# Packed words that carry their own number, written-out panel loops and a third gather buffer in a sparse graph kernel

**Profile.** The page is one execution under the profiler, slowest core; times in us unless marked ns, Lnnn a source line. Parts: engine busy times, 40 slices in busy tenths (PEclk is TensorE's granted clock), DMA queues, the critical chain, the costliest instruction groups (busy, mean ns, idle before and its releaser), DMA issues.

```text
span 403.7 us, 8147 instructions
## 1 busy us (share of the span) xinstructions
PE 220.3 (55%) x2580; PEld 187.6 (46%) x2586; DVE 244.2 (61%) x1233; ACT 118.5 (29%) x349; POOL 168.7 (42%) x180
## 2 busy tenths in 40 slices
PE   7922123255591843906705718878058695868740
PEld 3922112255491843906705608555036573647530
DVE  2010734869889899897598897774814453555330
ACT  3610121040413513505214424413511332332302
POOL 0000004728138074281570481730077777777700
PEclk9975555555585685775855857978668889896965
DMA  6999999999999999999710110300012333323210
GB/s 180 396 426 412 395 413 414 395 420 412 424 414 411 417 413 377 384 417 397 257 35 0 48 41 28 81 9 26 27 45 54 77 81 80 72 55 80 78 34 30
DMA packets 22298, 88.34 MB, mean 219 GB/s; under 512 B 4082, under 2 KB 8691, under 8 KB 14068
## 3 DMA queue, kind: packets, MB, share of 16 engines
q1 hardware_dynamic: 11700, 71.73, 44.1%
q0 software_dynamic: 4608, 9.74, 9.5%
q10 hardware_dynamic: 5952, 6.42, 4.5%
HBM read 81.46 MB, written 6.42 MB: 218 GB/s over the span
## 4 chain that ended last, share of the span: by engine, by line
DMA 28%; DVE 21%; issue 14%; POOL 14%; PE 11%; ACT 4%; SPq 4%; DVEq 1%; POOLq 0%; ACTq 0%
DMA s_ring<-adj_cols 23%; POOL s_gathered L350 13%; DMA s_gathered<-scaled_rows,s_idx 5%; DVE s_where L752 3%; SPq L323 2%; PE s_ps_att L493 2%; DVE s_top L748 2%; PE s_ps_att L551 2%; DVE s_spread L839 1%; ACT s_words_sb L588 1%; PE s_ps_words L424 1%; PE s_ps_shift L481 1%; DVE s_stats L995 1%; PE s_ps_slot L435 1%; DVE s_att L977 1%
## 5 line engine op out<-in xcount | busy, mean ns | idle before, releaser
L350 POOL DMA_INDIRECT s_gathered<-table_rows,s_idx x72 | 71.8, 997 | 165.6 <-PE s_ps_att L493 73.5
L350 POOL DMA_INDIRECT s_gathered<-scaled_rows,s_idx x72 | 69.3, 963 | 48.9 <-DMA scaled_rows<-s_scaled 27.2
L391 PE MATMUL s_ps_words<-s_pack_w,s_ring 128*128 128x8 bf16 x1024 | 33.5, 173 | 52.3 <-DMA s_ring<-adj_cols 52.0
L391 PEld LDWEIGHTS s_ps_words<-s_pack_w,s_ring 128*128 128x128 bf16 x1024 | 30.6, 103 | 54.7 <-DMA s_ring<-adj_cols 54.1
L551 PE MATMUL s_ps_att<-s_select,s_gathered 128*128 128x256 f32 (+1 forms) x144 | 32.5, 376 | 19.1 <-DMA s_gathered<-scaled_rows,s_idx 19.0
L551 PEld LDWEIGHTS s_ps_att<-s_select,s_gathered 128*128 128x128 f32 x144 | 25.9, 206 | 27.8 <-DMA s_gathered<-scaled_rows,s_idx 24.8
L493 PE MATMUL s_ps_att<-s_gathered,s_select 128*128 128x132 f32 x240 | 38.3, 332 | 1.0 <-DVE s_gathered L947 1.0
L493 PEld LDWEIGHTS s_ps_att<-s_gathered,s_select 128*128 128x128 f32 x240 | 36.8, 242 | 2.0 <-DVE s_gathered L947 2.0
L435 PE MATMUL s_ps_slot<-s_by_slot,s_select 128*128 128x64 f32 x240 | 32.1, 299 | 2.6 <-POOL s_select L311 2.6
L748 DVE MAX8 s_top<-s_words_sb 128x8 f32<-128x128 f32 x64 | 13.2, 278 | 33.2 <-ACT s_words_sb L588 27.4
L435 PEld LDWEIGHTS s_ps_slot<-s_by_slot,s_select 128*128 128x128 f32 x240 | 31.6, 216 | 2.8 <-issue 2.8
(11 more groups left out here) (153 smaller groups left out, 500.5 us busy)
## 6 DMA issues: line engine op xcount, KB each, us to landing
s_ring<-adj_cols SPq DMA_DIRECT2D x64, 1024.0 KB, 8.3
table_rows<-s_table ACTq DMA_DIRECT2D x4, 544.0 KB, 11.4
s_hidden<-x_cols SPq DMA_DIRECT2D x4, 512.0 KB, 6.0
scaled_rows<-s_scaled ACTq DMA_DIRECT2D x8, 256.0 KB, 2.3
out<-s_result ACTq DMA_DIRECT2D x8, 256.0 KB, 2.5
s_gathered<-table_rows,s_idx POOLq DMA_INDIRECT x72, 5.7
s_gathered<-scaled_rows,s_idx POOLq DMA_INDIRECT x72, 2.7
s_cst<-consts SPq DMA_DIRECT2D x1, 212.5 KB, 2.5
```

What stands on the lines that cost most here:

```text
L350: pool.indirect_dma_start(out=gathered[:, half, c, 0:width], out_offset=None, in_=source, in_offset=bass.IndirectOffsetOnAxis(ap=idx[:, ha ...
L391: ins = nc.tensor.matmul(ps_words[:, j, block:WORDS:BLOCKS], lhsT=values[:, b, j * P:(j + 1) * P, 1], rhs=pack_w[:], start=True, stop=True)
```

**Starting point.**

| what | value |
|---|---|
| time, median of 3 runs (lowest to highest) | 408.07 us (405.31 to 410.42) |
| the profiled execution | 405.46 us, span 403.7 us |
| mean granted TensorE clock | 0.705 |
| VectorE busy | 244.2 us (61%) |
| TensorE busy, matmuls / weight loads | 220.3 us (55%) / 187.6 us (46%) |
| GpSimd busy | 168.7 us (42%) |
| ScalarE busy | 118.5 us (29%) |
| adjacency loads | 64 of 1024.0 KB each |
| chain that ended last | DMA 28%, VectorE 21%, issue 14%, GpSimd 14%, TensorE 11% |

**Reference program.**

```python
# layer 0: attention over the neighbours, 4 heads
mask = (A + eye) > 0
Wh = (H @ W.T).reshape(n, HEADS, D_K)
e = score_l[:, :, None] + score_r.T[None, :, :]
e = where(e >= 0, e, 0.2 * e); e = where(mask[:, None, :], e, -inf)
out0 = elu(einsum('nhm,mhd->nhd', softmax(e, axis=2), Wh))
x = layernorm(x + out0)
# layer 1: normalised sum over the neighbours
A2 = A + 2 * eye; dis = rsqrt(sum(A2, axis=1))
out1 = relu((A2 * dis[:, None] * dis[None, :]) @ x @ W.T + b)
x = layernorm(x + out1)
```

**Patch.** Before the packing, TensorE writes the number 0 to 255 of each word into PSUM (two matmuls of one row each a panel), and the powers of two are multiplied by 256, so that a packed word holds its own number in its low bits. The search reads the number from the value; the index search and the operations that turned its answer into a key are gone. ScalarE copies two tiles at a time without a sum, and then counts non-empty words by a Sign with a sum, for the flag. The flag's bookkeeping is gathered into the end of the first phase. The panel loops of all engines are written out. The gathered rows and the select matrices have three buffers in place of two, the gathers read their indices from the array of all panels, and to make room the first phase's result overwrites x, whose rows are loaded after the projection.

```diff
+CODE = 256
+EXPONENT = 127 + 8
+FIRST_KEY = EXPONENT * WORDS
+DEPTH = 3
...
-        gathered = sb("gathered", [P, 2, CHUNKS, TAB])
+        gathered = sb("gathered", [P, DEPTH, CHUNKS, TAB])
...
-        select = sb("select", [P, 2, CHUNKS, SPAN * P])
+        select = sb("select", [P, DEPTH, CHUNKS, SPAN * P])
...
-        def pipeline(eng, turn, stages):
-            peeled = 4 if stages > 1 else 2
-            for q in range(peeled):
-                turn(q, q % 2, [k for k in range(stages) if q - k >= 0])
-            with eng.Fori(peeled // 2, PANELS // 2) as u:
-                for half in range(2):
-                    turn(2 * u + half, half, list(range(stages)))
-            for q in range(PANELS, PANELS + stages - 1):
-                turn(q, q % 2, [k for k in range(stages) if q - k < PANELS])
+        def pipeline(turn, stages):
+            for q in range(PANELS + stages - 1):
+                turn(q, q % 2, [k for k in range(stages) if 0 <= q - k < PANELS])
...
+            sp.wait_ge(proj_done, BLOCKS)
             sp.dma_start(x_sb[:], x_rows.rearrange("(b p) d -> p b d", p=P)).then_inc(x_loaded, 16)
-            with sp.Fori(1, PANELS) as q:
+            for q in range(1, PANELS):
...
                 pool.wait_ge(idx_ready, q + 1)
-                wait(pool, att_summed, q - 1)
-                gather(table_rows, TAB, half, rows_gathered[half], None)
+                wait(pool, att_summed, q + 1 - DEPTH)
+                gather(table_rows, TAB, q, rows_gathered, None)
...
-                pool.wait_ge(idx2_ready, q + 1)
-                wait(pool, agg_done, q - 1)
-                gather(scaled_rows, D, half, rows2_gathered[half], rows2_late[half], EARLY)
+                wait(pool, agg_done, q + 1 - DEPTH)
+                gather(scaled_rows, D, q, rows2_gathered, rows2_late, EARLY)
...
-                    wait(pe, words_summed, TILES * q)
+                    wait(pe, words_summed, 2 * TILES * q)
+                    for h in range(TILES // 2):
+                        nc.tensor.matmul(ps_words[:, 2 * h:2 * h + 2, :].rearrange("p j w -> p (j w)"), lhsT=one_w[:],
+                                         rhs=code_w[:], start=True, stop=True, skip_group_check=True)
...
-                                               start=True, stop=True)
+                                               start=False, stop=True, skip_group_check=True)
...
+                for h in range(TILES // 2):
+                    nc.scalar.activation(words_sb[:, 2 * h:2 * h + 2, :], ps_words[:, 2 * h:2 * h + 2, :], ACT.Copy)\
+                        .then_inc(words_copied, 1)
                 for j in range(TILES):
-                    nc.scalar.activation(words_sb[:, j, :], ps_words[:, j, :], ACT.Copy,
-                                         accum_out=packed_sum[:, one(TILES * q + j)]).then_inc(words_summed, 1)
+                    nc.scalar.activation(sign_of[:, j, :], ps_words[:, j, :], ACT.Sign, bias=eps[:, 2:3],
+                                         accum_out=signs[:, one(TILES * q + j)]).then_inc(words_summed, 2)
...
-                dve.wait_ge(words_summed, TILES * q + TILES)
+                dve.wait_ge(words_copied, TILES // 2 * (q + 1))
...
-                mark(*(nc.vector.max_index(where[:, j, 8 * s:8 * s + 8], top[:, 0, j, 8 * s:8 * s + 8], w)
...
-                exponent, power = bit[:, 0, :, :], bit[:, 1, :, :]
...
+                v = top[:]
+                mark(nc.vector.tensor_copy(all_top[:, tiles(q), :], v),
+                     nc.vector.tensor_copy(whole[:], v),
+                     nc.vector.tensor_scalar(power[:, 0, :, :], v.bitcast(I32), 0xFF << 23, None, ALU.bitwise_and))
+                yield
+                settle()
+                mark(nc.vector.tensor_scalar(code[:], whole[:], CODE - 1, None, ALU.bitwise_and))
                 for level in range(LEVELS):
...
+                    after = rest[:, level, :, :] if level < LEVELS - 1 else left_over[:, tiles(q), :]
+                    mark(nc.vector.tensor_tensor(after, v, power[:, level, :, :].bitcast(F32), ALU.subtract))
...
+                    mark(nc.vector.scalar_tensor_tensor(out=all_keys[:, :, level, :], in0=power[:, level, :, :],
+                                                        scalar=2.0 ** -23 * WORDS, in1=code[:], op0=ALU.mult,
+                                                        op1=ALU.add))
...
-            FIND, PLACE, INDEX, SLOT = 7 * TILES + 5 * LEVELS + 10, 4, 7, 3
+            FIND, PLACE, INDEX, SLOT = 5 * TILES + 3 * LEVELS + 8, 3, 6, 3
...
-                nc.vector.tensor_scalar(idx[:, half, :], edge_pos[:], -1.0, None, ALU.add).then_inc(idx_ready, 1)
-                mark(nc.vector.tensor_scalar(all_idx[:, one(q), :], edge_pos[:].unsqueeze(1), -1.0, None, ALU.add),
-                     nc.vector.tensor_copy(all_row[:, one(q), :], data[:, :, ROW].unsqueeze(1)))
+                nc.vector.tensor_scalar(all_idx[:, q, :], edge_pos[:], -1.0, None, ALU.add).then_inc(idx_ready, 1)
+                mark(nc.vector.tensor_copy(all_row[:, one(q), :], data[:, :, ROW].unsqueeze(1)))
```

More of the change, by code:

```diff
@@ L64 @@
 C_HIGH = C_LOW + BLOCKS
-C_ROWS = C_HIGH + BLOCKS
+C_CODE = C_HIGH + BLOCKS
+C_ROWS = C_CODE + WORDS
 C_EDGES = C_ROWS + ROWS
@@ L165, in sparse_path @@
         x_sb = sb("x_sb", [P, BLOCKS, D])
+        hidden = x_sb
+        x_t = x_sb[:].rearrange("p b d -> p (b d)")
         table = sb("table", [P, BLOCKS, TAB])
@@ L183, in sparse_path @@
         all_row = sb("all_row", [P, PANELS, CHUNKS])
-        hidden = sb("hidden", [P, BLOCKS, D])
-        x_t = hidden[:].rearrange("p b d -> p (b d)")
         words_sb = sb("words_sb", [P, TILES, WORDS])
[L189 to L193, removed]
+        top = sb("top", [P, TILES, SLOTS])
+        all_top = sb("all_top", [P, BLOCKS, SLOTS])
+        rest = sb("rest", [P, LEVELS - 1, TILES, SLOTS])
+        left_over = sb("left_over", [P, BLOCKS, SLOTS])
+        power = sb("power", [P, LEVELS, TILES, SLOTS], I32)
+        whole = sb("whole", [P, TILES, SLOTS], I32)
+        code = sb("code", [P, TILES, SLOTS], I32)
+        is_key = sb("is_key", [P, TILES, SLOTS])
         all_keys = sb("all_keys", [P, TILES, LEVELS, SLOTS])
         rest_keys = sb("rest_keys", [P, TILES, LEVELS * SLOTS])
-        keys = sb("keys", [P, TILES, SLOTS])
+        raw_keys = sb("raw_keys", [P, TILES, SLOTS])
+        keys = sb("keys", [P, BLOCKS, SLOTS])
         no_key = sb("no_key", [P, 2, TILES, SLOTS])
@@ L266, in sparse_path @@
         vec_find, vec_place, vec_index = sem("vec_find"), sem("vec_place"), sem("vec_index")
-        counted, first_done = sem("counted"), sem("first_done")
+        counted, first_done, keys_split = sem("counted"), sem("first_done"), sem("keys_split")
         middle_ready, distance_ready, spread_ready = sem("middle_ready"), sem("distance_ready"), sem("spread_ready")
         edges_spread, edges_saved, idx_ready = sem("edges_spread"), sem("edges_saved"), sem("idx_ready")
-        rows_gathered = [sem(f"rows_gathered{i}") for i in range(2)]
+        rows_gathered = [sem(f"rows_gathered{i}") for i in range(DEPTH)]
         vec_slot, vec_max, vec_score, vec_weight = sem("vec_slot"), sem("vec_max"), sem("vec_score"), sem("vec_weight")
@@ L283, in sparse_path @@
         vec_flag, bad_ready, bad_summed, flag_set = sem("vec_flag"), sem("bad_ready"), sem("bad_summed"), sem("flag_set")
-        idx2_ready, select2_ready = sem("idx2_ready"), sem("select2_ready")
-        rows2_gathered = [sem(f"rows2_gathered{i}") for i in range(2)]
-        rows2_late = [sem(f"rows2_late{i}") for i in range(2)]
+        select2_ready = sem("select2_ready")
+        rows2_gathered = [sem(f"rows2_gathered{i}") for i in range(DEPTH)]
+        rows2_late = [sem(f"rows2_late{i}") for i in range(DEPTH)]
         now_ready, agg_done, agg_saved, lin_done = sem("now_ready"), sem("agg_done"), sem("agg_saved"), sem("lin_done")
@@ L345, in _, with gather @@
         def _(pool):
-            def gather(source, width, half, done, late, early=CHUNKS):
+            def gather(source, width, q, done, late, early=CHUNKS):
                 pool.sem_inc(pool_gate, 1)
@@ L350, in gather @@
                     pool.indirect_dma_start(
-                        out=gathered[:, half, c, 0:width], out_offset=None, in_=source,
-                        in_offset=bass.IndirectOffsetOnAxis(ap=idx[:, half, c:c + 1], axis=0))\
-                        .then_inc(done if c < early else late, 16)
+                        out=gathered[:, q % DEPTH, c, 0:width], out_offset=None, in_=source,
+                        in_offset=bass.IndirectOffsetOnAxis(ap=all_idx[:, q, c:c + 1], axis=0))\
+                        .then_inc((done if c < early else late)[q % DEPTH], 16)
             pool.wait_ge(table_stored, 16 * PIECES)
@@ L360, in turn @@
                 pool.wait_ge(idx_ready, q + 1)
-                wait(pool, att_summed, q - 1)
-                gather(table_rows, TAB, half, rows_gathered[half], None)
```

(127 more changed lines are left out.)

68 lines of the change are left out of this document (34 added, 34 removed).

**Forecast.** The prediction took VectorE to bound the first phase and GpSimd's gathers the second. Gains of 14 + 3 + 5 + 3 = 25 us, less 1 us for the shared DMA, gave 24 us: 384 us, range 373 to 397.

**Outcome.** The edit saved 5.3% of the run time.

The changed kernel took 386.59 us (median of 4 runs, 384.66 to 391.07) beside 406.88 us for the kernel before: a ratio of 0.947, 95% interval 0.938 to 0.957. The first profiled execution was one of 391.07 us, 4.5 us over its median, so the rows here are those of the second profile, whose span is 381.8 us.

A forecast was written before the change was run, and what follows sets the result against it.

The forecast's parts named there:

- The turns get shorter: First phase, four turns before the last search: 14 us from the shorter search; the 5.47 us gap should go with the loops.
- A turn should fall by the vector work that goes: First-phase turn: without about 2.1 us of index search and 1.4 us of small operations, from 26.0 to about 22.5 us.
- The loads stand near: First phase: loads alone would allow a turn of 20.3 us; 1 us taken back because loads and vector engine stand close.
- The last search and the last gather: End of first phase: 3 us from the last panel's shorter search, about 3 us from its gather not awaiting an earlier sum.
- The second phase gives nothing: Second phase: bound by 72 gathers on GpSimd, 91.0 us; it keeps them, so no gain.
- The way to no gain: First phase: fetching written-out code stalls each of four more turns by 5.47 us, 22 us, ending at 406 us.

**Why the time fell, and how the prediction stands to it.**

**The main cause.** The kernel became 21.9 us shorter from span to span, and 19.2 us of that because the four turns in which all stages run fell from 110.76 to 91.53 us. With the loops of the kernel before written out and nothing else, they took 99.92 us: 10.8 us are the loops. All the rest of the change but the third buffer (the packed numbers with the shorter search, the new flag count and their bookkeeping) took them to 93.69 us: 6.2 us. The third buffer took them to 91.53 us: 2.2 us. In medians of the whole kernel the three steps are 9.0, 8.9 and 3.6 us. They were taken in this order only, and their sizes may shift in another; the parts of the second step were not run one by one.

**The turns get shorter (right in sum, wrong in its parts).** The prediction gave the four turns 14 us from the shorter search and 5 us from one gap of VectorE, 5.47 us long, at the loop's way back: 19 us, and 19.2 us was measured. But the parts were mis-sized. The loops were worth about twice the gap: the turn that held it fell from 32.15 to 24.75 us, and the two looped turns beside it fell by 2.0 and 1.4 us as well. That looped turns are longer apart from the gap was priced at nothing; the one written-out turn at hand, 26.0 us, looked no shorter than they are. That turn was a poor measure: with all loops written out it still takes 25.54 us, with 23.73 us of work for VectorE, and the three behind it 24.75 to 24.87 us with about 23 us, at the same DMA share of 1.01 in the next two.

**"A turn should fall by the vector work that goes" (the step that failed).** The prediction let every microsecond that VectorE was spared come off the turn. From the kernel with written-out loops to the changed kernel with two buffers, 3.0 us of VectorE's work left each turn on average, and 1.6 us left the turn (99.92 to 93.69 us, over four). The search alone shows it best: 2.1 us of index searches put back into each turn of the changed kernel cost 3.2 us in all, 0.4 us in each full turn. Two other limits stood close behind. In the full turns VectorE now waits 1.3 us on average for TensorE's sum over the edges, a wait that is gone again when the search is back. That sum is 30 matmuls: they took 5.3 to 6.2 us in these turns, where the granted clock during them was 0.55 to 0.68, between the two levels of 1.2 and 2.4 GHz, and 3.64 us later in the first phase, at a granted clock of 1.00 (2.4 GHz), to which it had risen in a stretch that TensorE was busy throughout (220 to 228 us). In the first three turns the loads set the pace, so nothing taken from VectorE could show there: the fourth search began between 110.3 and 112.1 us in every kernel that loads the whole matrix, and at 93.64 us when half of the loads were left out. With half of the loads left out the same search cost 9.75 us in medians in place of 3.2 us, so the loads hid most of it.

**The loads stand near (underrated).** The prediction put them at 20.3 us a turn, from the matrix alone, and took back 1 us for them. With all traffic, two turns that they set took 21.6 and 22.6 us at a DMA share of 1.01. In the full turns they hold less: in the traced execution at half the traffic, which was 3.7 us over the median, the four took 89.54 us in place of 91.53.

**The last search and the last gather (near in sum).** 3 us each were predicted; from the last search to the second phase 70.06 us became 64.80, 5.3 us. By steps, the written-out loops made this stretch 2.9 us longer, the second step 6.1 us shorter and the third buffer 2.0 us shorter. The last gather began 22.0 us after the last search in place of 27.9, yet of the 5.0 us that the third buffer alone brings it forward only 2.0 arrive, because TensorE's sums of three successive panels, with VectorE's work between them, end this stretch.

**The second phase gives nothing (wrong by 4.4 us).** Its gathers are as many and follow each other at the same 1.25 us, but the first takes 6.15 us in place of 1.53 us. VectorE now builds the select matrices of three panels in one row, 27 operations, and the gather ends only when they have. In the kernel before with its loops written out, in the changed kernel with two buffers and in the changed kernel, the row that the gather met had 9, 18 and 27 of them, and it took 1.58, 3.99 and 6.15 us. This is read from the traces side by side; a kernel that only holds the selects back was not run. The Trainium skill's page "SBUF — State Buffer", in the section "Who interferes with whom", says that such VectorE operations can take a port pair that they share with GpSimd, and that the other engine then stands still. The trace agrees in this: the gather ended 0.9 us after the last select, and an undisturbed one takes 0.94 us. That this port pair is what held the gather no run here shows.

**The way to no gain (did not come).** Written-out code was feared to stall in each of four more turns as the loop did, 22 us in all. The written-out turns of the kernel before took 24.75 to 25.54 us, none with such a gap. The prediction read the gap as one of the engines; it was VectorE's: of its 5.47 us TensorE was busy for all and ScalarE for 3.5. What VectorE waited for in it no row shows; it is only shown that it goes with the loops.

The forecast of 384 us met 386.59 us in part by luck: the search was put at 17 us and the step that holds it measured 8.9 us, with 3.8 us of what the second phase lost in it; the loops were put at 5 us and measured 9.0 us; the third buffer was put at 3 us and measured 3.6 us. These errors partly cancelled.

**What to carry to other kernels.**

Work taken from the busiest engine pays only up to the next wait: look for what that engine will then wait for, and for stretches where it isn't the limit at all (here the turns that the loads hold). What a looped turn costs is not only the gap at its way back: here the looped turns beside it were 1.4 to 2.0 us longer as well, and one written-out turn didn't show it. A deeper buffer also lets an engine run ahead in one long row, and a transfer that has to get in beside it may wait for the row's end, as the first gather of the second phase did here.

**What was not expected of the hardware.**

An indirect DMA of GpSimd that meets a row of VectorE selects of 0.243 us each was held up to the end of the row of 27, 6.15 us, and didn't get in between two of them. The gap of 5.47 us in which VectorE waited for nothing recorded came at the one way back of the first phase's loop, and not in the same kernel with its loops written out.
